# A recurrent layer's feed-forward in another bank pair, its sum one step later, and two powers in one

## What was changed

Value blocks are accumulated into F1 instead of B0, each one between hidden blocks, and PE waits for the gate's read of F1 first; ACT reads the gate ahead of the value copy and then does all four squared relus. The sum embedding + x2 and the nibble step (the sum's user) move to the next step, on POOL and on DVE. DVE's list is reordered: embedding statistics ahead of the back gate, back norm ahead of the end of attention. The two embedding powers are computed by one instruction on 16 columns: the second one is (var * (1 + eps) + eps * eps) ** -0.5, from one more DVE instruction.

```diff
@@ gpsimd
                 def rstd_emb(f):
-                    r, v = rs[LN_EMB], rs_ln1
                     pool.wait_ge(var_ready[LN_EMB], f + 1)
-                    pool.tensor_tensor(r[:, :], veps[LN_EMB][:, :], exponent[:, :], ALU.pow)
+                    pool.tensor_tensor(rs_emb[:, :, :].rearrange("p a t -> p (a t)"),
+                                       veps_emb[:, :, :].rearrange("p a t -> p (a t)"), exponent[:, :], ALU.pow)
                     pool.drain()
-                    pool.tensor_tensor(v[:, :], mv[LN_EMB][:, :, 1], r[:, :], ALU.mult)
...
-                    pool.tensor_tensor(v[:, :], v[:, :], exponent[:, :], ALU.pow)
-                    pool.drain()
-                    pool.tensor_tensor(v[:, :], v[:, :], r[:, :], ALU.mult)
-                    pool.tensor_tensor(nb[LN_EMB][:, :], nmean[LN_EMB][:, :], r[:, :], ALU.mult).then_inc(rstd_ready[LN_EMB], 1)
+                    pool.tensor_tensor(nb[LN_EMB][:, :], nmean[LN_EMB][:, :], rs[LN_EMB], ALU.mult).then_inc(rstd_ready[LN_EMB], 1)
                 def step(f, b, e, emb_next=True):
+                    if e is not None:
+                        rstd(LN_NIB, e + 1)
+                        pool.tensor_tensor(nb[LN_NIB][:, :], nmean[LN_NIB][:, :], rs[LN_NIB][:, :], ALU.mult)
+                        pool.tensor_scalar(rs[LN_NIB][:, :], rs[LN_NIB][:, :], 1.0, None,
+                                           ALU.add).then_inc(rstd_ready[LN_NIB], 1)
+                    if b is not None:
+
+                        pool.drain()
+                        pool.tensor_tensor(emb_x2, emb_kept, x2, ALU.add).then_inc(sum_ready, 1)
...
-                    if b is not None:
-                        rstd(LN_NIB, b + 1)
...
-                    if f is not None:
-
-                        pool.tensor_tensor(emb_x2, emb_kept, x2, ALU.add).then_inc(sum_ready, 1)
@@ vector
+                    if n == LN_EMB:
+
+                        dve.tensor_scalar(veps_emb[:, 1, :], mv[n][:, :, 1], 1.0 + LN_EPS, LN_EPS * LN_EPS, ALU.mult, ALU.add)
...
                 def front_out(f):
 
                     dve.wait_ge(x1_ready, f + 1)
+                    if not (isinstance(f, int) and f == 0):
+                        dve.wait_ge(sum_ready, f)
...
-                    dve.tensor_tensor(rk[:, :], gateB[:, :], B0[:, :], ALU.mult).then_inc(rk_ready, 1)
+                    dve.tensor_tensor(rk[:, :], gateB[:, :], F1[:, :], ALU.mult).then_inc(rk_ready, 1)
...
                     if e is not None:
-                        end_attention(e)
+                        back_nibble(e)
                     if b is not None:
                         back_norm(b)
+                    if e is not None:
+                        end_attention(e)
...
                     if f is not None:
                         front_wkv(f)
+                        if emb_next:
+                            emb_stats(f + 1)
                     if b is not None:
                         back_gate(b)
                     if f is not None:
-                        if emb_next:
-                            emb_stats(f + 1)
                         front_out(f)
-                    if b is not None:
-                        back_nibble(b)
@@ scalar
-                    if e is not None:
-                        act.wait_ge(rstd_ready[LN_ATT], e + 1)
-                        normalize(LN_ATT, lambda j: X_tok[:, e * TPB + j, :], lambda j: H_tok[:, e * TPB + j, :])
                     if b is not None:
                         act.wait_ge(nrmB_T, b + 1)
...
+                    if e is not None:
+                        act.wait_ge(rstd_ready[LN_ATT], e + 1)
+                        normalize(LN_ATT, lambda j: X_tok[:, e * TPB + j, :], lambda j: H_tok[:, e * TPB + j, :])
...
-                        act.wait_ge(proj, 3 * f + 2)
+                        act.wait_ge(proj, 3 * f + 3)
+                        act.activation(gate[:, :], F1[:, :], ACT.Sigmoid).then_inc(gate_ready, 1)
                         act.activation(vs[:, :], F0[:, :], ACT.Copy).then_inc(kv_copied, 1)
                     if b is not None:
-                        squared_relu(0, b)
...
+                        for j in range(HID // P):
+                            squared_relu(j, b)
@@ tensor
+                def value_block(j, b):
+                    return wide(F1, w_fv[:, j, :], hidden[:, j, :], start=(j == 0), stop=(j == HID // P - 1))
...
                         pe.wait_ge(mixB_ready, b + 1)
-                        for j in range(HID // P):
-                            hidden_block(j, b)
+                        hidden_block(0, b)
+                        hidden_block(1, b)
+                        if f is not None:
+                            pe.wait_ge(gate_ready, f + 1)
+                        for j in range(2):
+                            hidden_block(j + 2, b)
+                            value_block(j, b)
                         pe.wait_ge(relu_out, 4 * b + 3)
                         shifted(B1, TO_FR, hB).then_inc(fr_done, 1)
+                        value_block(2, b)
                         pe.wait_ge(relu_out, 4 * b + 4)
-                        for j in range(HID // P):
-                            last = wide(B0, w_fv[:, j, :], hidden[:, j, :], start=(j == 0), stop=(j == HID // P - 1))
-                        last.then_inc(kv_done, 1)
+                        value_block(3, b).then_inc(kv_done, 1)
```

More of the change, by code:

```diff
@@ L72, in token_major @@
             return buf[:, 0:SEQ].rearrange("p (t c) -> p t c", t=TPB)
-        exponent = sb("exponent", [P, TPB])
+        exponent = sb("exponent", [P, 2 * TPB])
         empty = sb("empty", [P, TPB, ROW])
@@ L88, in stage_rwkv @@
         rs = [sb(f"rs{n}", [P, TPB]) for n in range(N_LN)]
+        veps_emb = sb("veps_emb", [P, 2, TPB])
+        rs_emb = sb("rs_emb", [P, 2, TPB])
+        veps[LN_EMB], rs[LN_EMB], rs_ln1 = veps_emb[:, 0, :], rs_emb[:, 0, :], rs_emb[:, 1, :]
         nmean = [sb(f"nmean{n}", [P, TPB]) for n in range(N_LN)]
         nb = [sb(f"nb{n}", [P, TPB]) for n in range(N_LN)]
-        rs_ln1 = sb("rs_ln1", [P, TPB])
         w_now = sb("w_now", [P, 4, D])
@@ L201, in rstd_emb @@
                 def rstd_emb(f):
-                    r, v = rs[LN_EMB], rs_ln1
                     pool.wait_ge(var_ready[LN_EMB], f + 1)
-                    pool.tensor_tensor(r[:, :], veps[LN_EMB][:, :], exponent[:, :], ALU.pow)
+                    pool.tensor_tensor(rs_emb[:, :, :].rearrange("p a t -> p (a t)"),
+                                       veps_emb[:, :, :].rearrange("p a t -> p (a t)"), exponent[:, :], ALU.pow)
                     pool.drain()
-                    pool.tensor_tensor(v[:, :], mv[LN_EMB][:, :, 1], r[:, :], ALU.mult)
-                    pool.drain()
-                    pool.tensor_tensor(v[:, :], v[:, :], r[:, :], ALU.mult)
-                    pool.drain()
-                    pool.tensor_scalar(v[:, :], v[:, :], LN_EPS, None, ALU.add)
-                    pool.drain()
-                    pool.tensor_tensor(v[:, :], v[:, :], exponent[:, :], ALU.pow)
-                    pool.drain()
-                    pool.tensor_tensor(v[:, :], v[:, :], r[:, :], ALU.mult)
-                    pool.tensor_tensor(nb[LN_EMB][:, :], nmean[LN_EMB][:, :], r[:, :], ALU.mult).then_inc(rstd_ready[LN_EMB], 1)
+                    pool.tensor_tensor(nb[LN_EMB][:, :], nmean[LN_EMB][:, :], rs[LN_EMB], ALU.mult).then_inc(rstd_ready[LN_EMB], 1)
                 def rstd(n, count):
                     pool.wait_ge(var_ready[n], count)
-                    pool.tensor_tensor(rs[n][:, :], veps[n][:, :], exponent[:, :], ALU.pow)
+                    pool.tensor_tensor(rs[n][:, :], veps[n][:, :], exponent[:, 0:TPB], ALU.pow)
                     pool.drain()
                 def step(f, b, e, emb_next=True):
+                    if e is not None:
[6 more added lines that the diff above has]
+                        pool.tensor_tensor(emb_x2, emb_kept, x2, ALU.add).then_inc(sum_ready, 1)
                     if e is not None:
@@ L238, in step @@
                         pool.sem_inc(rstd_ready[LN_X2], 1)
-                    if b is not None:
-                        rstd(LN_NIB, b + 1)
-                        pool.tensor_tensor(nb[LN_NIB][:, :], nmean[LN_NIB][:, :], rs[LN_NIB][:, :], ALU.mult)
-                        pool.tensor_scalar(rs[LN_NIB][:, :], rs[LN_NIB][:, :], 1.0, None,
-                                           ALU.add).then_inc(rstd_ready[LN_NIB], 1)
-                    if f is not None:
-                        pool.tensor_tensor(emb_x2, emb_kept, x2, ALU.add).then_inc(sum_ready, 1)
                 pool.wait_ge(ids_ready, 1)
@@ L292, in ln_stats @@
                     dve.tensor_scalar(nmean[n][:, :], mv[n][:, :, 0], -1.0, None, ALU.mult)
-                    dve.tensor_scalar(veps[n][:, :], mv[n][:, :, 1], LN_EPS, None, ALU.add).then_inc(var_ready[n], 1)
+                    if n == LN_EMB:
```

(3 more changed lines are left out.)

## What the kernel has to compute

```python
h = take(emb, x)                          # (8, 1024, 128)
z = layernorm(layernorm(h), ln1)          # two norms, one after the other
k, v, sr = Wk(mix(z)), Wv(mix(z)), sigmoid(Wr(mix(z)))
x1 = layernorm(h) + Wo(sr * wkv_scan(decay, first, k, v))
g = layernorm(x1, ln2)
kk = square(relu(Fk(mix(g))))             # hidden width 512
h = h + x1 + sigmoid(Fr(mix(g))) * Fv(kk)
h = h + ffn(layernorm(h))                # next: attention(layernorm(h))
```

## The kernel as it stood

| what | value |
|---|---|
| median of 3 runs | 3495.95 us (3495.23 to 3507.14) |
| profiled execution, its own time | 3496.88 us |
| its span | 3495.1 us |
| mean granted TensorE clock | 0.886 of full speed |
| recurrent stage, from the start to DVE's last statistics in it | 521.5 us |
| busy in the span: PE, DVE, ACT, POOL | 2715.0, 2356.8, 1630.7, 1255.4 us |
| in the stretch from 197.00 to 252.70 us: PE, DVE, ACT, POOL | 37.74, 49.13, 26.16, 26.20 us |

### Its profile

One profiled execution on the slowest core, in us unless ns is written; L12 is line 12 of the kernel. 1 busy time (PEld: TensorE's weight loads), 2 busy tenths in 40 slices (PEclk: granted clock), 3 DMA queues, 4 the chain that ended last, 5 costly groups with the idle time before them and its releaser, 6 DMA issues. The chain is left out here.

```text
span 3495.1 us, 54825 instructions
## 1 busy us (share of the span) xinstructions
PE 2715.0 (78%) x15830; PEld 1191.2 (34%) x15837; DVE 2356.8 (67%) x4505; ACT 1630.7 (47%) x2841; POOL 1255.4 (36%) x1940
## 2 busy tenths in 40 slices
PE   3767655999989999999779999999999995553452
PEld 1333321333333333333213333333333332442231
DVE  5888855776767777777267776767777772787224
ACT  2544421555655555555515555556555554332110
POOL 4354413233323342332133232333333421355573
PEclk8888775999999999999869999999999997776675
DMA  1500001001011010110010010010100100000336
GB/s 59 169 7 11 6 0 59 26 33 41 16 49 36 29 47 25 41 38 20 3 55 32 25 47 31 35 38 19 50 34 29 47 11 7 18 13 9 93 98 166
DMA packets 138035, 137.21 MB, mean 39 GB/s; under 512 B 39611, under 2 KB 104153, under 8 KB 137728
## 3 DMA queue, kind: packets, MB, share of 16 engines
q1 hardware_dynamic: 127488, 122.28, 10.7%
q0 software_dynamic: 10240, 11.25, 1.1%
HBM read 79.44 MB, written 63.05 MB: 41 GB/s over the span
## 5 line engine op out<-in xcount | busy, mean ns | idle before, releaser
L1232 ACT ACTIVATE s_pt<-s_scoreT 128x512 f32<-128x512 f32 x2048 | 1111.1, 596 | 843.8 <-PE s_scoreT L1343 696.6
L993 DVE TENSOR_REDUCE s_mg<-s_score 128x32 f32<-128x1024 f32 x1024 | 1241.1, 1222 | 357.0 <-PE s_score L1305 334.8
L1350 PE MATMUL s_psV<-s_pt,s_v_aug 128*64 128x512 f32 x4096 | 1071.0, 600 | 1.3 <-ACT s_oT L1216 0.9
L1305 PE MATMUL s_score<-s_ka,s_qa 96*64 96x512 bf16 x4096 | 650.8, 396 | 103.2 <-DVE s_mg L993 71.1
L1343 PE MATMUL s_scoreT<-s_qa,s_ka 99*64 99x512 bf16 x4096 | 649.1, 387 | 47.1 <-ACT s_pt L1232 38.0
L896 POOL TENSOR_TENSOR s_mg<-s_mg,s_mx 128x512 f32<-128x512 f32 x64 | 67.0, 1047 | 1149.5 <-DVE s_mx L1000 1149.5
L1343 PEld LDWEIGHTS s_scoreT<-s_qa,s_ka 99*64 99x64 bf16 x4096 | 226.7, 110 | 622.5 <-ACT s_pt L1232 459.4
L1350 PEld LDWEIGHTS s_psV<-s_pt,s_v_aug 128*64 128x64 f32 x4096 | 292.9, 137 | 186.7 <-ACT s_oT L1216 18.0
L1305 PEld LDWEIGHTS s_score<-s_ka,s_qa 96*64 96x64 bf16 x4096 | 234.9, 112 | 345.8 <-DVE s_mg L993 135.7
L1601 POOL DMA_INDIRECT slot_x<-s_rows,s_slot_b x128 | 127.8, 999 | 118.8 <-DVE s_slot_b L1719 79.5
L1914 POOL DMA_INDIRECT pair_y<-s_ye,s_xe x128 | 125.1, 977 | 71.5 <-issue 37.6
(11 more groups left out here) (267 smaller groups left out, 3378.5 us busy)
## 6 DMA issues: line engine op xcount, KB each, us to landing
parts_dram<-s_parts SPq DMA_DIRECT2D x32, 768.0 KB, 3.3
s_ka<-parts_dram SPq DMA_DIRECT2D x128, 96.0 KB
s_qa<-parts_dram SPq DMA_DIRECT2D x128, 96.0 KB
slot_x<-s_empty SPq DMA_DIRECT2D x16, 516.0 KB, 7.0
s_xe<-slot_x SPq DMA_DIRECT2D x32, 258.0 KB, 2.7
pair_y<-s_empty SPq DMA_DIRECT2D x16, 512.0 KB, 7.0
s_ka<-parts_dram SPq DMA_DIRECT2D x128, 64.0 KB
s_qa<-parts_dram SPq DMA_DIRECT2D x128, 64.0 KB
```

The costliest lines, as they stand in the source:

```text
L993: dve.tensor_reduce(mg[s % 2][:, i, :], score[:, i % 2, :, :].rearrange("p b n -> p (b n)").rearrange("p (g n) -> p g n", g=GROUPS), AX.X, ...
L1232: act.activation(pt[:, h, i % 2, :], scoreT[:, h, :], ACT.Exp, scale=SCALE).then_inc(exp_done, 1)
L1305: last = pe.matmul(score[c * TILE:(c + 1) * TILE, i % 2, half, :], qa[r][0:KROWS, h, bass.ts(2 * t + c, TILE)], ka[r][0:KROWS, h, bass.ts( ...
L1350: last = pe.matmul(psV[h * VW:(h + 1) * VW, :], v_aug[p][:, t, h, :], pt[:, h, i % 2, :], start=(t == 0), stop=(t == TPB - 1))
```

## Timing with the edit

Faster: a run takes 1.4% less time than it did.

The changed kernel takes 3455.27 us, the median of 4 runs (3448.97 to 3457.30), and the kernel before takes 3501.55 us on the same chip (4 runs, 3495.23 to 3511.24). The ratio is 0.9862, with a 95% interval of 0.9832 to 0.9893: 46.3 us between the medians, 48 us by the ratio (37 to 59 us by its interval). The ratio is not the quotient of the medians, so the two can differ by some us. One execution of a later kernel was in a slow state (3695.29 us at a granted clock of 0.78, where every other one listed had 0.879 or more) and is left out of every median here.

A forecast was written before the change was run, and what follows sets the result against it. VectorE was taken to set the recurrent stage's pace. Gains of 23.5 + 4 + 2.5 + 3.2 + 6.5 + 3 = 42.7 us gave 3453 us, stated as 3455, 8 times in 10 between 3443 and 3472 us.

The forecast's parts named there:

- The wait after y and the wait for ks go: Recurrent steps on VectorE: embedding statistics and earlier value blocks leave the gate 0 to 0.5 us; 13 us of work covers ks.
- the value blocks were said to end 1 to 2 us sooner relative to y: Full steps: value blocks, two of them running while the relus go, end 1 to 2 us sooner relative to y.
- A full step falls from 56.6 to 51.9 us, 23.5 us in five: Recurrent loop: filling VectorE's idle gaps makes each full step 4.7 us shorter, 23.5 us over five.
- the way to a slower kernel: Attention copies delay exponentials, gate and value copy; each step gains a 5 us kv-path wait: about 3500 us; slower overall 0.02.
- The wait for ks was worth its whole 0.6 to 2.1 us: Before each step's first scan: VectorE's 0.6 to 2.1 us wait until ks is copied goes, even at the low clock.
- The step ahead of them gains 4 us: The step before the five full steps of the recurrent stage becomes 4 us shorter.
- Start and first step gain 2.5 us: Start and first step of the recurrent stage: the shorter embedding power chain gives about 2.5 us.
- the power chain hidden in full steps: Full steps: the embedding's power chain on GpSimd gets shorter and is hidden.
- In the tail the gate comes 3.2 us sooner: Tail of the recurrent stage: the gate waits 3.2 us less.
- The last mix comes a further 6.5 us sooner: Tail: the last block's back norm no longer stands behind the end of attention, so its mix comes 6.5 us sooner.
- The exposed feed-forward of the last block loses 3 us: Tail: the last block's feed-forward, exposed for 20.96 us, loses about 3 us as value blocks fill PE's waits.
- Later stages follow directly: Behind the recurrent stage: later stages are untouched and follow directly, giving 3453 us, stated as 3455.

## Looking back

### Why the prediction was right in the number and wrong in steps of its sum

The kernel became faster because waits of VectorE in the recurrent stage went away. (In this section y is the product with which the front's scan work ends on VectorE, ks the copy of k on ScalarE that the step's first scan waits for, the gate VectorE's product of the back's gate with the sum of the value blocks, and the mix VectorE's token mix of the back.) That stage is 33.64 us shorter in the trace, of a measured difference of 46.3 us. With the value blocks moved between the hidden blocks in the kernel before, and ScalarE's gate and relus ordered to suit, the stage was 27.13 us shorter: in the full steps the last value block no longer ends 3.65 to 5.49 us after y, but at most 0.91 us after it. This is the main cause. TensorE's rows show where it comes from: in a steady step, behind TensorE's product that feeds the back's gate, two value blocks are left instead of four, 3.60 us instead of 7.03 us, while the way from the first hidden block to that product is no shorter (12.10 us instead of 11.40 us).

The forecast was 3455 us and the measured time 3455.27 us. That agreement is partly luck: the forecast put 42.7 us into the stage, where only 33.64 us were, and said that later stages would be untouched, where 12.7 us more appeared between the medians; and it was taken off 3495.95 us, while the kernel before, measured beside the changed one, took 3501.55 us. Step by step:

- **The wait after y and the wait for ks go.** Right. Both idle times are zero in a steady step after, and VectorE's list is still the pace. But one size in it was wrong: the value blocks were said to end 1 to 2 us sooner relative to y. With them alone they ended at least 3.4 us sooner in every full step, enough to take nearly the whole wait without the statistics that were to fill the rest.
- **A full step falls from 56.6 to 51.9 us, 23.5 us in five.** Too large: it fell to 53.23 us, 17.06 us in five. The failed step is that nothing new was priced in for the end of attention, which moved later. The attention copies on ScalarE, which wait for it, now stand ahead of the exponentials, and VectorE waits 1.60 us for the second exponential. The prediction named copies that hold up the exponentials as the way to a slower kernel, by way of a late value path and with 5 us per step, and gave them nothing in the likeliest case; the hold-up was there, at a third of that size, and it struck at the second scan. With the copies moved behind the exponentials a full step took 52.33 us, so that their place costs 0.90 us net. A clamp on VectorE that took 0.69 us takes 1.37 us after the change, beside a copy on GpSimd; that is 0.7 us more per step which the prediction did not have.
- **The wait for ks was worth its whole 0.6 to 2.1 us.** It was not: with the value blocks alone, where this wait remains (0.94 to 1.84 us in the full steps), a full step is 53.00 us, no longer than with the whole change. The reorder swaps one wait for another.
- **The step ahead of them gains 4 us.** Right: 4.02 us.
- **Start and first step gain 2.5 us.** Too small: 5.4 us in this trace, 4.3 us in a second one. The fused power ends earlier than the two by more than was reckoned; with the two powers put back the stage was 8.7 us longer. The prediction also called the power chain hidden in full steps. In the new order it is not: the front norm follows the sum at once, and the old chain costs 0.7 us per step.
- **In the tail the gate comes 3.2 us sooner.** Too large: 0.05 us in this trace, 1.74 us in two others of the same stage. With the value blocks alone the piece from the last front step's first scan to its gate was 27.98 us against 33.62 us before; in the changed kernel it was 33.57 us and twice 31.88 us. The relus start 15.56 us after that scan instead of 11.54 us, behind the late exponentials. The further 1.7 us of the one trace are TensorE's clock: its third hidden block took 3.64 us at a granted clock of 0.53 of full speed, where it took 1.99 us at 1.00 when the same kernel was measured again. What lowered the clock there is not shown.
- **The last mix comes a further 6.5 us sooner.** Right: 6.36 us, as the back norm no longer stands behind the end of attention. From the gate to this mix it is 18.99 us, also with the new order alone, against 25.35 us before and 25.96 us with the value blocks alone.
- **The exposed feed-forward of the last block loses 3 us.** Wrong: 0.78 us. Before, PE waited there 0.5 us at most once the relus had begun, so there were no waits worth 3 us for the value blocks to fill; the work of PE itself fills the time. PE (TensorE) was busy for 20.02 us of the 23.54 us from mix to gate. The prediction took a part of VectorE's 20.96 us of idle time as if PE were idle in it too.
- **Later stages follow directly.** Half right. A kernel with the change and a filled 38 us, whose attention stage begins at 531.61 us, took 3504.89 us against 3507.17 us for the one before. But on top of the stage's gain both measurements of the changed kernel show 13 to 15 us more by the ratio (3 to 25 us by the intervals), and the kernel with the filled 38 us 9 us (2 to 15 us). It goes along with TensorE's granted clock: the part behind the recurrent stage took at most 2968.3 us in the four traces where that clock reads 0.90 and at least 2971.5 us in the four where it reads 0.89. Why the changed kernel would be granted more stays open; no run told whether the earlier start, the fused power, the buffers or something else makes it. The attention stage alone, the same instructions, took from 2475 to 2501 us in the eight traces, so one trace can't settle it.

### What to carry to other kernels

Two edits that attack the same wait do not add: moving the end of the awaited work forward and putting other work into the wait shortened the stage by 27.1 and 18.4 us apart and by 24.9 us together, before the fused power brought it to 33.6 us. When work is moved within one engine's list, ask what other engines have queued behind its result in a fixed order; here a copy that nobody needed soon stood ahead of three exponentials that were needed at once. And where a forecast meets the total, compare it piece by piece all the same.

### What the runs showed of the hardware

In these traces a small operation on GpSimd is longer beside some work on VectorE. The same 128x8 power took 1.66 us at the median and 3.58 us where it started 0.16 us after the scan of VectorE (it ended 1.45 us after the scan did); the tiny product behind it took 0.96 us instead of 0.20 us beside a two-input operation of VectorE. In the kernel before, the same power, begun beside per-tile norms, took 1.75 us. In the other direction, VectorE's clamp over 1024 columns took 1.37 us instead of 0.69 us while GpSimd's copy of 1024 columns ran. These rows are of the timeline of the kernel before, in a steady step, with the same power and product undisturbed by a scan:

```profile
252.68 2.13 DVE L297 TENSOR_SCALAR s_fk<-ACC,s_mv,s_rs 128x128 f32<-128x128 f32 x8
...
252.85 1.75 POOL L219 TENSOR_TENSOR s_rs<-s_veps,s_exponent 128x8 f32<-128x8 f32 x1 [4.71 <-DVE s_veps L293]
...
254.75 0.20 POOL L225 TENSOR_TENSOR s_nb<-s_nmean,s_rs 128x8 f32<-128x8 f32 x1
```

The Trainium skill, in "SBUF — State Buffer", section "SBUF: two separate sides", says that VectorE (in a two-port mode or with two SBUF inputs) and GpSimd lock a shared pair of ports for a whole instruction, that the one that starts first has them, and that the loser blocks fully. The trace of the changed kernel agrees: GpSimd's product starts at 190.00 us and ends at 190.96 us, 0.05 us after VectorE's two-input subtraction (189.69 to 190.91 us), and VectorE's clamp, begun at 192.18 us, ends at 193.55 us, 0.55 us after GpSimd's copy (to 193.00 us).

The 16-column power took 2.94 us, against 2 x 1.68 us for two of 8 columns: fusing two saves only 0.4 us in the powers themselves. In a steady step the whole chain took 5.74 us before (235.63 to 241.37 us) and 3.95 us after (218.96 to 222.91 us); the other 1.4 us are the four small operations and the pauses that went away.
